# A last tile of 64 rows in an expert layer: high and low parts as one stationary block

## The edit

With 320 or 448 rows the last tile's 64 rows of `h_h` and 64 rows of `h_l` are laid side by side in a new tile `half_rows` (128 stationary columns). VectorE fills it behind each `h_l`: one copy of the high part and one subtraction for the low part, for both places where a half tile can lie, in every step of every expert. Two products, with `w2_h` and with `w2_l`, then put the high half's sums in partitions 0 to 63 of bank 4 and the low half's in partitions 64 to 127; the product of the two low parts is thus added too. At the end of such an expert ScalarE copies bank 4 to `half_sums`, and a float32 product with `fold` (two identity matrices of 64, one above the other) adds the halves into the tile's own bank. ScalarE makes that copy for every expert, also where no tile has 64 rows.

```diff
+            half_rows = sb("half_rows_high_low", [P, UPL, 2, P], F32R)
+            half_sums = sb("half_tile_sums", [P, D])
...
# ScalarE, end of an expert
-                for i in range(ST):
+                for i in range(3):
+                    rows_hi(e + 1, i)
+                act.wait_ge(half_added, e + 1)
+                act.activation(half_sums[:], psum[:, HALF_BANK, :], ACT.Copy).then_inc(half_copied, 1)
+                for i in range(3, ST):
                     rows_hi(e + 1, i)
...
# TensorE
+            def half_products(at, k, tile, first):
+                block = tile[0] - 2
+                pe.wait_ge(half_split, at)
+                y, both = psum[:, HALF_BANK, :], half_rows[:, k, block, :]
+                pe.matmul(y, both, w2_h[:, k, :], start=first, stop=False, skip_group_check=not first)
+                return pe.matmul(y, both, w2_l[:, k, :], start=False, stop=True, skip_group_check=not first)
+
+            def fold_half(e, tile):
+                i, rows, _, counts_for = tile
+                pe.wait_ge(half_copied, e + 1)
+                pe.matmul(psum[0:rows, i, :], fold[:], half_sums[:], start=True, stop=True)\
+                    .then_inc(odd_rows, counts_for)
...
# in down_first and down
-                    ins = down_tile(0, tile, True)
+                    if tile[1] < P:
+                        ins = half_products(e * FU + 1, 0, tile, True)
+                    else:
+                        ins = down_tile(0, tile, True)
...
# in last_downs
-                turn_row(e + 1, 2)
+                turn_row(e + 1, 2, nothing_halved=not halved)
                 pe.wait_ge(w2_split, e * FU + (UPL + FU))
                 pe.wait_ge(h_split, e * FU + (UPL + FU))
-                tiles = tiles_of(n, 1)
+                if halved:
+                    half_products((e + 1) * FU, 1, tiles[-1], False).then_inc(half_added, 1)
                 for tile in tiles[:-2]:
                     down_tile(1, tile, False)
...
                 turn_row(e + 1, 4)
-                down_tile(1, tiles[-1], False)
+                if halved:
+                    fold_half(e, tiles[-1])
+                else:
+                    if tiles[-1][0] == HALF_BANK:
+                        pe.wait_ge(half_copied, e + 1)
+                    down_tile(1, tiles[-1], False)
...
# VectorE, at the start of the program
+            dve.tensor_tensor(fold[:], ident[:, 0:P // 2], ident[:, P // 2:P], ALU.add)
# VectorE, hidden_lo, in every step
                 low(slice(NARROW if u == 0 else 0, ROW)).then_inc(h_split, 1)
+                b0 = main_start(u) + 2 * P
+                f, hi = (r[:, u % 2, b0:b0 + 2 * P].rearrange("p (b n) -> p b n", b=2)[:, :, 0:P // 2]
+                         for r in (h_f, h_h))
+                dve.tensor_copy(half_rows[:, u % 2, :, 0:P // 2], hi)
+                dve.tensor_tensor(half_rows[:, u % 2, :, P // 2:P], f, f32(hi), ALU.subtract).then_inc(half_split, 1)
```

More of the change, by code:

```diff
@@ L64 @@
 ROW_BANKS = (5, 6, 7, 5, 6)
+HALF_BANK = 4
 SLOTS = [
@@ L213, in build @@
         ident = ctx.enter_context(nc.sbuf_tensor("ident", [P, P], F32))
+        fold = ctx.enter_context(nc.sbuf_tensor("fold_halves", [P, P // 2], F32))
         tgx = ctx.enter_context(nc.sbuf_tensor("tanh_gx", [P, 1], F32))
@@ L382, in build @@
         even_down = sem("even_down")
+        half_added = sem("half_added")
+        half_copied = sem("half_copied")
+        half_split = sem("half_split")
         odd_rows = sem("odd_rows")
@@ L1004, in _, with turn_row @@
             pe.wait_ge(phase1_done, 3)
-            def turn_row(e, i):
+            def turn_row(e, i, nothing_halved=False):
                 pe.wait_ge(gathered[i], 16 * e + 16)
@@ L1011, in turn_row @@
                                        ident[:])
+                    if c == 0 and nothing_halved:
+                        ins.then_inc(half_added, 1)
                 ins.then_inc(xg_turned, 1)
@@ L1059, in down @@
                 for tile in tiles_of(n, k):
-                    ins = down_tile(k, tile, False)
+                    if tile[1] < P:
+                        ins = half_products(at + (1 - k), k, tile, False)
+                        if k == 1:
+                            ins.then_inc(odd_rows, tile[3])
+                    else:
+                        ins = down_tile(k, tile, False)
                 if k == 0:
@@ L1067, in last_downs @@
                 pe.wait_ge(h_gelu, e * FU + (UPL + FU))
+                tiles = tiles_of(n, 1)
+                halved = tiles[-1][1] < P
                 turn_row(e + 1, 1)
-                turn_row(e + 1, 2)
+                turn_row(e + 1, 2, nothing_halved=not halved)
                 pe.wait_ge(w2_split, e * FU + (UPL + FU))
                 pe.wait_ge(h_split, e * FU + (UPL + FU))
-                tiles = tiles_of(n, 1)
+                if halved:
+                    half_products((e + 1) * FU, 1, tiles[-1], False).then_inc(half_added, 1)
                 for tile in tiles[:-2]:
```

## What the kernel has to compute

```python
x = x + tanh(g_xattn) * cross_attention(layernorm(x), ctx)         # 16 heads, 128 keys
xn = layernorm(x)
vals, idx = top_k(xn @ router_w.T + router_b, 2)
gates = softmax(vals)                                              # renormalised over the kept ones
packed = rows of xn, in order of arrival, in 640 slots for each expert
h = gelu(einsum('ecd,edf->ecf', packed, w1) + b1)                  # 512 -> 2048
expert_out = einsum('ecf,efd->ecd', h, w2) + b2                    # 2048 -> 512
x = x + tanh(g_ffn) * (the two gated expert rows of each token, added)
```

## Baseline

| what | value |
|---|---|
| median of three runs | 2003.94 us (2002.36 to 2005.83) |
| time of the profiled execution | 2001.98 us |
| its span | 2000.2 us |
| TensorE (PE) busy | 1860.4 us, 93% |
| VectorE (DVE) busy | 1075.5 us, 54% |
| ScalarE (ACT) busy | 1128.9 us, 56% |
| mean granted TensorE clock | 0.972 of full |
| share of the chain that ended last | PE 80%, DVE 9%, issue 5%, ACT 4% |

### Profiler output for the unedited kernel

The page is one execution under the profiler, slowest core; times in us unless marked ns, Lnnn a source line. Parts: engine busy times, 40 slices in busy tenths (PEclk is TensorE's granted clock), DMA queues, the critical chain, the costliest instruction groups (busy, mean ns, idle before and its releaser), DMA issues.

```text
span 2000.2 us, 30343 instructions
## 1 busy us (share of the span) xinstructions
PE 1860.4 (93%) x9780; PEld 1563.7 (78%) x9781; DVE 1075.5 (54%) x2151; ACT 1128.9 (56%) x2422; POOL 628.9 (31%) x430
## 2 busy tenths in 40 slices
PE   6899999996399999999999999999999999999994
PEld 4677777773297889889988988888888888998893
DVE  6578888866255443563365355554545455337432
ACT  3777777773165544674475457665555555448442
POOL 0333555553403040323053123422314041305403
PEclk8999999998599999999999999999999999999997
DMA  6022221112434351454254326535435353326512
GB/s 226 22 85 85 78 81 63 62 53 94 129 132 128 125 130 70 116 174 115 89 164 130 115 75 193 154 103 152 122 125 130 116 145 108 109 89 188 153 47 26
DMA packets 83988, 225.01 MB, mean 112 GB/s; under 512 B 12578, under 2 KB 13218, under 8 KB 83955
## 3 DMA queue, kind: packets, MB, share of 16 engines
q1 hardware_dynamic: 63042, 181.18, 25.8%
q0 software_dynamic: 20912, 43.42, 11.2%
HBM read 184.04 MB, written 40.52 MB: 112 GB/s over the span
## 4 chain that ended last, share of the span: by engine, by line
PE 80%; DVE 9%; issue 5%; ACT 4%; POOL 2%; DMA 1%; DVEq 0%; POOLq 0%; SPq 0%; ACTq 0%
PE banks L831 14%; PE banks L833 13%; PE banks L832 13%; PE banks L1039 11%; PE banks L1040 11%; PE banks L1041 11%; ACT prob L678 2%; PE banks L1010 2%; PE banks L893 1%; PE banks L905 1%; DVE y_sb L1497 1%; DVE stats L1158 1%; DVE x L1242 1%; DMA slot_table<-entry,dest 1%; POOL slot_table L573 1%
## 5 line engine op out<-in xcount | busy, mean ns | idle before, releaser
L1487 DVE TENSOR_TENSOR h_l<-h_f,h_h 128x768 fp32r<-128x768 f32 (+2 forms) x272 | 253.6, 936 | 656.3 <-ACT h_h L791 655.9
L790 ACT ACTIVATE h_f<-banks,b_cur 128x768 f32<-128x768 f32 (+2 forms) x272 | 235.5, 866 | 467.1 <-PE banks L833 467.0
L831 PE MATMUL banks<-xT_h,w_h 128*128 128x384 f32 (+4 forms) x1344 | 445.2, 331 | 7.2 <-issue 5.9
L639 POOL TENSOR_SCALAR y_w<-y_sb,tab_cur 128x512 f32<-128x512 f32 x80 | 183.7, 2297 | 842.0 <-DVE y_sb L1497 842.0
L833 PE MATMUL banks<-xT_h,w_l 128*128 128x384 f32 (+4 forms) x1344 | 444.1, 330 | 0.0
L832 PE MATMUL banks<-xT_l,w_h 128*128 128x384 f32 (+4 forms) x1344 | 443.4, 330 | 0.0
L1039 PE MATMUL banks<-w_h,h_h 128*128 128x512 f32 (+1 forms) x1008 | 400.7, 397 | 6.6 <-DVE h_l L1487 6.2
L1040 PE MATMUL banks<-w_l,h_h 128*128 128x512 f32 (+1 forms) x1008 | 394.6, 392 | 0.0
L1041 PE MATMUL banks<-w_h,h_l 128*128 128x512 f32 (+1 forms) x1008 | 393.2, 390 | 0.0
L831 PEld LDWEIGHTS banks<-xT_h,w_h 128*128 128x128 f32 x1344 | 254.8, 190 | 33.4 <-issue 6.8
L832 PEld LDWEIGHTS banks<-xT_l,w_h 128*128 128x128 f32 x1344 | 254.9, 190 | 17.2
(11 more groups left out here) (153 smaller groups left out, 2319.4 us busy)
## 6 DMA issues: line engine op xcount, KB each, us to landing
raw_w<-in_w SPq DMA_DIRECT2D x258, 512.0 KB, 4.1
out_rows<-x SPq DMA_DIRECT2D x37, 256.0 KB, 3.1
x_sb<-in_x SPq DMA_DIRECT2D x8, 1024.0 KB, 6.3
xr<-in_x SPq DMA_DIRECT2D x8, 1024.0 KB, 8.2
xn_rows<-xn SPq DMA_DIRECT2D x32, 256.0 KB, 2.1
b_sb<-in_b SPq DMA_DIRECT2D x16, 256.0 KB, 4.5
xg<-xn_rows,tab_next POOLq DMA_INDIRECT x85, 4.3
xn_rows<-x SPq DMA_DIRECT2D x5, 256.0 KB
```

The lines of the kernel that those rows point to most:

```text
L639: pool.tensor_scalar(y_w[:, i, :], y_sb[:, i, :], tab_cur[:, i, 1:2].bitcast(F32), None, ALU.mult).then_inc(y_weighted, 1)
L790: act.activation(h_f[:, u % 2, cols], h_filling(u)[:, cols], ACT.Gelu, bias=bias)
L831: pe.matmul(dst, ah, bh, start=(i == 0), stop=False)
L1487: return dve.tensor_tensor(h_l[:, u % 2, cols], h_f[:, u % 2, cols], f32(h_h[:, u % 2, cols]), ALU.subtract)
```

## Forecast, written ahead of the run

TensorE was taken to set the pace in the expert phase. From 2003.9 us, minus 22 for products, plus 5.5 for the fold, 3 for expert ends and 1.5 for the smallest expert, gives 1992 us, range 1984 to 2000.

## On the chip

The edit saved 0.58% of the run time.

The kernel after takes 1992.57 us (median of 4 runs, 1991.18 to 1994.28), the kernel before in the same comparison 2004.77 us. The ratio is 0.9942, 95% interval 0.9927 to 0.9957: 12 us faster, at the predicted 1992 us. A second comparison gave 1991.47 against 2002.73 us, ratio 0.9939 (0.9922 to 0.9956).

The account below looks back on a forecast made before the run.

Parts of the forecast that it names:

- 96 products at 0.23 us: TensorE's expert steps with a 64-row tile: one of three products goes in each of 96 steps, 22 us less.
- The stationary block of 128 columns: Half-tile products on TensorE: loading 128 columns in place of 64 keeps the same distance between products, no added time.
- The fold: End of each of six experts with a half tile: one plain f32 product, estimated 0.9 us each, 5.5 us back.
- VectorE's two operations: All 256 steps: 0.65 us for both, slack within long experts; 3 us at ends, 1 to 2 in the smallest expert.
- ScalarE's copy of the halves: Expert's end: the copy falls before the row transposes ScalarE has to wait for anyway, so no time was added.
- The mechanism at the ends: Expert ends with few tiles: VectorE's shift exceeds xT_l's 0.6 us margin and delays transposes, 0.4 us at eight of 16.
- The way to a slower kernel: Short experts' steps: VectorE's 0.65 us delays the split on TensorE's path, 31 us over 48 steps, 2020 us; slower: chance 0.06.

Follow-up runs that it names:

- VectorE's part alone: Kernel before plus VectorE's copy and subtraction in every step, nothing reading the new tile, TensorE keeping three products: 2005.59 us, ratio 1.0021.
- four edited kernels: Kernel before plus VectorE's two operations: 2005.59 us; kernel after without them: 1984.03, with a third half-tile product: 2009.12, with the fold twice: 1992.91.

## Afterwards

### Why the prediction was right

The time came out as forecast, 1992.57 us against 1992 us, and the kernel is faster because TensorE, which has almost no pause in the expert phase, makes 96 products less. (An expert has 16 steps; six of the 16 experts have a last tile of 64 rows, three with 320 rows in all and three with 448, and each of their steps makes two products for it in place of three.) In steady steps the distance from one step to the next fell from 3.83 to 3.59 us with 320 rows and from 5.16 to 4.94 us with 448 rows, one product each.

- **96 products at 0.23 us, 22 us.** Right. From the steps: 3 x 16 x 0.24 + 3 x 16 x 0.22 = 22.1 us. With a third product put back in each step the expert phase grew by 19.3 us, 0.23 us in every step but those where TensorE waits in any case. It was decisive to read the distance of the starts (0.23 us) and not the listed duration (0.39 us), which would have made 37 us of it.
- **The stationary block of 128 columns costs no more than one of 64.** Right: the load went from 134 to 188 ns, hidden behind the product before. With a third product put back a 320-row step took 3.82 us with blocks of 128 columns, against 3.83 us with blocks of 64 in the kernel before.
- **The fold, the float32 product that adds the halves at such an expert's end, 6 x 0.9 = 5.5 us.** Nearly right: made twice, it added 0.87 us to each 320-row expert and about 0.6 us to a 448-row one that follows another expert with a fold, 4.3 us in all. The single fold can be read from the kernel without VectorE's part: a 320-row expert is 3.04 us shorter there than before, where 16 products less give 3.84, and a 448-row one 2.69 us, where they give 3.52. So the fold and what else the end has cost 0.8 us each, 4.9 us. The Trainium skill, "FP8 and Floating Point Precision", section "TensorE Precision Notes", counts four passes for a true float32 product. Worked out from that count, an estimate: four passes at the 0.23 us of an fp32r product here would be 0.92 us; the 0.87 us of the 320-row experts is near it.
- **VectorE's two operations cost 3 us, 0.4 us at eight of the 16 experts' ends, and 1 to 2 us more in the smallest expert.** The sum of 4.5 us held, the places did not, and this is the step that failed; that its errors cancelled is luck. With VectorE's part (a copy and a subtraction that fill the block in every step) taken out of the kernel after, the expert phase was 4.3 us shorter; added up by experts at like clocks the part costs about 5 us. The mechanism at the ends, a later split of the next expert's rows, is there with 0.33 us at each end with 320 or 384 rows and 0.3 to 0.4 us at the 256-row one, five ends in place of eight. Ends with 448, 512 and 640 rows paid nothing. The larger share lies where the forecast had least, in an expert's first steps: 0.6 us with 320 rows, 0.2 to 0.3 us with 448 and about 0.5 us with 256, seven experts, about 3 us. VectorE comes there with a backlog from the last expert, and the new operations stand ahead of the split of w1 that TensorE's next `up` needs. The delay of VectorE's queue was also over-sized: 0.65 us was the estimate, the two are listed with 0.22 and 0.28 us in a steady step, and the split of w1 behind them starts 0.35 us later than before (1.21 us after the start of the hidden block's split against 0.87 us).
- **ScalarE's copy of the halves costs nothing.** Not shown in full. Experts with 512 or 640 rows, which also make the copy, kept their stretch (89.30 and 141.92 us), but for the 3rd (640 rows), where the clock differed, and the 11th. The 11th (512 rows), which follows an expert with a fold, grew by 0.3 us. It did so without VectorE's part as well (89.62 us against 89.31), and not with VectorE's part alone, so the copy, the fold or the new order of TensorE's work is behind it. The copy was not tried alone.
- **The way to a slower kernel, VectorE's time reaching TensorE in all short steps, 2020 us.** Did not happen. After the first steps the distance is 3.59 or 3.60 us with 320 rows, with VectorE's part and without it.

The sum from the traces is -22.1 + 4.9 (fold) + 3 x 1.0 + 3 x 0.3 (VectorE, half-tile experts) + 0.8 (256 rows) + 0.3 (384 rows) = -12.2 us. Measured in the expert phase: -13.9 and -13.5 us in the two pairs of traces. Two things were not in the forecast. The clock after a pause was higher in one 640-row expert, which gave about 1.5 us; it was low there in all four edited kernels, so this is no merit of the change. And one 512-row expert grew by 0.3 us, whose cause is open. The attention phase, where the change only adds one small operation, was 1.0 to 3.8 us longer in the traces after than before; whether the change does that is open, since the same attention code also took 544.4 us once. Without it the profiled pair would differ by 14 us and not by 10. So the main terms carried the forecast, but that the whole time met it within 1 us is partly luck: the clock gave and the attention phase took, and the forecast had neither.

### What to carry to other kernels

When a stationary operand fills half of the array's columns and the products are bound by the moving operand, its high and low parts side by side turn three products into two; the price of one product is the distance of starts in the timeline. What another engine must prepare for that competes with what the bounding engine needs next: here two short operations ahead of the w1 split cost 0.6 us in each 320-row expert. Whether placing them behind that split wins it back was not tried. Cut the traces at a mark that each stage has; stretches that repeat within 0.1 us settled here what whole runs, spread over several us, could not.

### What was not expected of the hardware

- A copy of 128 elements on VectorE was listed with 0.92 us where GpSimd was scaling rows and issuing an indirect DMA, and with 0.21 us when it came next; a subtraction of 512 elements with 1.39 us in the same place of the kernel before, 0.68 us elsewhere. GpSimd's own scaling was listed with 2.31 us there against 1.57 us (times on GpSimd are rough). The Trainium skill, "SBUF — State Buffer", section "SBUF: two separate sides", describes a pair of ports that VectorE and GpSimd share, held by one of them for a whole instruction. Both engines are slower in the overlap, which agrees with it; that it is this lock was not tried.
- The granted clock after TensorE's pause at the start of the 3rd expert was low in both traces of the kernel before and full in both of the kernel after, and low again in one trace of each of the four edited kernels. The full clock followed pauses of 2.77 and 2.55 us, the low one pauses of 1.97 to 2.99 us.
